# Interleaving the last three batches at the end of an attention phase, on one core of Trainium2

### What does this kernel compute?

```
x = x + L0_attn(layernorm(x))     # 16 query heads, 8 key heads of 16, rope, softmax, W_O
x = x + L0_ffn(layernorm(x))      # 8 experts, top 2 of sigmoid scores + bias, and a shared MLP
x = x + L1_attn(layernorm(x))     # A = sum_s(k/|k| * v); y = (A * q) @ W_out.T + b_out, plus the normed rows
x = x + L1_ffn(layernorm(x))      # ternary weights: w3q @ (sigmoid(w1q x) * (w2q x))

# L0_ffn
logits = X @ gate_w.T
scores = sigmoid(logits); _, idx = top_k(scores + router_bias, 2)
w = scores[idx] / sum(scores[idx])
out = sum_e w_e * (silu(X @ W1[e]) * (X @ W3[e])) @ W2[e]
shared = (silu(X @ sw1.T) * (X @ sw3.T)) @ sw2.T
```

### What does the change do?

Three things change. First, each engine has its own order string for the regular steps (`A_PE`, `A_ACT`, `A_DVE`, `A_POOL`) without empty pieces, and a string of its own for the end (`END_...`), which takes the place of steps 8 to 10: upper-case letters are the units of step 8, lower-case t, w, s those of step 9, r the shared MLP of batch 7, and E, p, q the routers of batches 5, 6 and 7, which are a unit of their own now (`route`). Second, the last batch's output projection and the transposes of its norm go to `bank_p`, which the projections of Q no longer use, and its two parts to `ahT_hi`, `ahT_lo`; the ranks of batch 6 go to `bank_s[1]`. So that these buffers stay whole until batch 7 is done, `ahT` and `wb_hi` change places in SBUF. Third, the down products of `feed` wait for the third split only at block 4 of the first token tile. In the regular steps the order of instructions is the same on every engine; some of them have one wait more (`r_eq_r` of the batch before on ACT's `r_e`, `o_slo` on PE's rank, `o_th` on DVE's choice).

```diff
-PATTERN_A = "ASQAAQAQLTSAATSQSLTSASALQWAAQQAFAWSFWFAFAQFQFAFF"
+A_PE = "AASQAAAAQAATSATSSTSASEALWAAQQAFAFWFAFAQFQFAFF"
+A_ACT = "SQQQLSASQSTAALQAAQQAAWAAQA"
+A_DVE = "AASAAAAAALTSTSESELTESELWWQFWFWFFQFQFFF"
+A_POOL = "QQQLQEEQWE"
+
+END_PE = "ASAAAAATSATATSASAASAASAEWAAAWAsttstwpssswsqrqrrrrr"
+END_ACT = "SSATSAASAAAAAAWAsstsswqrrrr"
+END_DVE = "AAASATAAASATETSSESEEWWWWtststppwwspwspwsqqqrqrrrr"
+END_POOL = "EEWEpwppqqq"
...
-        def phase_a(*streams):
...
-            for step in range(-1, BATCHES + 3):
-                live = {c: stream[c](step - lag) for c, lag in LAGS.items() if 0 <= step - lag < BATCHES}
-                for c in PATTERN_A:
+        def phase_a(order, end, **streams):
+            for step in range(-1, BATCHES):
+                live = {c: streams[c](step - lag) for c, lag in LAGS.items() if c in order and 0 <= step - lag < BATCHES}
+                for c in order:
                     if c in live:
                         next(live[c])
+                assert all(next(rest, False) is False for rest in live.values())
+            late = {"A": ("A", LAST), "T": ("T", LAST - 1), "W": ("W", LAST - 1), "S": ("S", LAST - 2),
+                    "t": ("T", LAST), "w": ("W", LAST), "s": ("S", LAST - 1), "r": ("S", LAST),
+                    "E": ("E", LAST - 2), "p": ("E", LAST - 1), "q": ("E", LAST)}
+            live = {c: streams[n](b) for c, (n, b) in late.items() if n in streams and c in end}
+            for c in end:
+                next(live[c])
...
+        def out_banks(b):
+            return bP if b == LAST else bG
+
+        def normed(b):
+            return (aT_hi, aT_lo) if b == LAST else (bT_hi, bT_lo)
+
         def ranks(b):
-            return (bP if b == LAST else bG)[1][:, 0:NT * EXPERTS + EXPERTS]
+            return {LAST: bP[1], LAST - 1: bS[1]}.get(b, bG[1])[:, 0:NT * EXPERTS + EXPERTS]
...
@@ scalar, shared @@
                     if b < LAST:
+                        if b >= 1:
+                            act.wait_ge(r_eq_r, b)
                         ops.activation(r_e[:, t * EXPERTS:(t + 1) * EXPERTS], bG[0][:, SHID:GW], ACT.Exp, scale=-1.0)
...
@@ vector @@
+            def route(b):
                 if b == LAST:
                     dve.wait_ge(r_e_r, 1)
-                    choose(b)
-                    one_hot(b)
-                    gated(b, 0)
-                    yield
-                    rank(b)
-                    place(b)
+                else:
+                    dve.wait_ge(o_th, at(b, NT, NT))
+                choose(b)
+                yield
+                one_hot(b)
+                yield
+                rank(b)
+                yield
+                place(b)
+                if b == LAST:
                     tile_table()
...
@@ tensor, output @@
                 pe.wait_ge(a_clo, b + 1)
                 if b == 0:
                     pe.wait_ge(wa_lo_r, 3)
-                else:
+                elif b < LAST:
                     pe.wait_ge(o_xs, b)
-                for t in range(NT):
-                    ins = exact(bG[0][:, t * D:(t + 1) * D], lambda k: oT_hi[:, k * S + t * P:k * S + (t + 1) * P],
+                else:
+                    pe.wait_ge(a_ev_act, 3 * BATCHES)
+                    pe.wait_ge(a_ev_dve, 3 * BATCHES)
+                for t in range(NT):
+                    ins = exact(out_banks(b)[0][:, t * D:(t + 1) * D], lambda k: oT_hi[:, k * S + t * P:k * S + (t + 1) * P],
...
-                if b >= 1:
+                if 1 <= b < LAST:
                     pe.wait_ge(r_rk, b)
-                four(bG[1], hB).then_inc(o_ps, 1)
+                four(out_banks(b)[1], hB).then_inc(o_ps, 1)
...
@@ tensor @@
+            def route(b):
+                if b == LAST:
+                    pe.wait_ge(o_lo, b + 1)
+                    for t in range(NT):
+                        ins = two(gates[:, t * EXPERTS:(t + 1) * EXPERTS], *normed(b), t, O_UP, UPW, SHID, GW)
+                    ins.then_inc(o_gate, 1)
+                    yield
+                elif b == LAST - 1:
+                    pe.wait_ge(a_exp, 16 * BATCHES)
+                else:
+                    pe.wait_ge(o_slo, at(b, NT, NT))
+                rank(b)
+                yield
...
@@ tensor, feed @@
-                pe.wait_ge(f_tlo, at(b, 3, 3))
+                pe.wait_ge(f_tlo, at(b, 3, 2))
                 for t in range(NT):
                     for n in range(FCH):
+                        if t == 0 and n == 4:
+                            pe.wait_ge(f_tlo, at(b, 3, 3))
```

More of the change, by code:

```diff
@@ L535, in project @@
                 yield
-                for _ in range(4):
-                    yield
-            def first(b):
-                for _ in range(A_SLOTS["F"]):
-                    yield
-            def attend(b):
-                for _ in range(A_SLOTS["A"]):
-                    yield
-            def tail(b):
-                for _ in range(A_SLOTS["T"]):
-                    yield
             def output(b):
@@ L582, in shared @@
                 yield
-                if b == LAST:
-                    for _ in range(5):
-                        yield
-            phase_a(front, project, first, attend, tail, output, shared)
+            phase_a(A_POOL, END_POOL, L=front, Q=project, W=output, E=shared)
             pool.wait_ge(m_tab, 1)
@@ L744, in output @@
             def output(b):
-                yield
-                yield
-                take(bG[1], bT_hi[:, :], o_ps, b + 1, o_hi)
+                take(out_banks(b)[1], normed(b)[0][:, :], o_ps, b + 1, o_hi)
                 yield
             def shared(b):
-                if b == LAST:
-                    act.wait_ge(o_gate, 1)
-                    act.wait_ge(r_pk_r, b)
-                    ops.activation(r_e[:, :], gates, ACT.Exp, scale=-1.0).then_inc(r_e_r, 1)
                 for t in range(NT):
@@ L765, in shared @@
                     yield
+            def route(b):
+                act.wait_ge(o_gate, 1)
+                act.wait_ge(r_pk_r, b)
+                ops.activation(r_e[:, :], gates, ACT.Exp, scale=-1.0).then_inc(r_e_r, 1)
                 yield
-                yield
-                yield
-            phase_a(front, project, first, attend, tail, output, shared)
+            phase_a(A_ACT, END_ACT, L=front, Q=project, A=attend, T=tail, W=output, S=shared, E=route)
             def tiles():
@@ L975, in attend @@
                     maxima(b, u)
-                    if u % 2:
-                        yield
-                for _ in range(11):
                     yield
@@ L1006, in output @@
                 yield
-                split(bG[1], bT_hi[:, :], bT_lo[:, :], o_hi, b + 1, o_lo)
+                split(out_banks(b)[1], normed(b)[0][:, :], normed(b)[1][:, :], o_hi, b + 1, o_lo)
                 yield
@@ L1484, in shared @@
                 pe.wait_ge(o_lo, b + 1)
+                hi, lo = normed(b)
                 if b == LAST:
[L1486 to L1488 removed]
+                    pe.wait_ge(o_xs, b)
+                    pe.wait_ge(o_slo, at(b, NT, 0))
                 for t in range(NT):
@@ L1516, in shared, with route @@
                 ins.then_inc(o_dn, 1)
-                if b < LAST:
-                    rank(b)
                 yield
+            def route(b):
+                if b == LAST:
+                    pe.wait_ge(o_lo, b + 1)
+                    for t in range(NT):
+                        ins = two(gates[:, t * EXPERTS:(t + 1) * EXPERTS], *normed(b), t, O_UP, UPW, SHID, GW)
+                    ins.then_inc(o_gate, 1)
+                    yield
+                elif b == LAST - 1:
[3 more added lines that the diff above has]
+                rank(b)
                 yield
-            phase_a(front, project, first, attend, tail, output, shared)
+            phase_a(A_PE, END_PE, L=front, Q=project, F=first, A=attend, T=tail, W=output, S=shared, E=route)
             pe.wait_ge(m_tab, 1)
```

76 lines of the change are left out of this document (13 added, 63 removed).

### What does the profiler show before the change?

One profiled execution on the slowest core, in us unless ns is written; L12 is line 12 of the kernel. 1 busy time (PEld: TensorE's weight loads), 2 busy tenths in 40 slices (PEclk: granted clock), 3 DMA queues, 4 the chain that ended last, 5 costly groups with the idle time before them and its releaser, 6 DMA issues.

```text
span 673.3 us, 10458 instructions
## 1 busy us (share of the span) xinstructions
PE 528.7 (79%) x3558; PEld 426.3 (63%) x3558; DVE 404.4 (60%) x981; ACT 292.4 (43%) x617; POOL 281.4 (42%) x417
## 2 busy tenths in 40 slices
PE   2265879889888888887765489999626899999976
PEld 2243445656556565656455489989515798888875
DVE  2353364767677585656443367698334678888643
ACT  2403636373636455361520046755312445455432
POOL 3705152553627264540303354433167666654300
PEclk9556788999999898998996689999857799999988
DMA  8600000020100101010100058733341111100000
GB/s 292 252 0 18 1 8 26 2 63 1 49 17 18 33 1 49 1 48 1 49 0 32 9 150 247 196 111 103 128 139 48 31 40 40 39 27 16 17 17 31
DMA packets 32931, 39.56 MB, mean 59 GB/s; under 512 B 9808, under 2 KB 27728, under 8 KB 32240
## 3 DMA queue, kind: packets, MB, share of 16 engines
q1 hardware_dynamic: 26016, 25.31, 11.1%
q0 software_dynamic: 4432, 9.33, 5.2%
q10 hardware_dynamic: 2432, 4.26, 2.1%
HBM read 27.25 MB, written 11.51 MB: 58 GB/s over the span
## 4 chain that ended last, share of the span: by engine, by line
PE 56%; DVE 18%; ACT 11%; issue 5%; POOL 4%; DMA 4%; ACTq 1%; SPq 0%; DVEq 0%; POOLq 0%
PE bank_c L1395 5%; DVE nmx L966 4%; ACT pT L729 4%; PE bank_p L1295 3%; PE bank_s L1426 3%; PE bank_c L1377 3%; PE bank_s L1295 3%; PE bank_c L1299 3%; PE bank_g L1299 2%; PE bank_c L1301 2%; PE bank_c L1300 2%; PE bank_c L1676 2%; PE bank_g L1301 2%; PE bank_g L1300 2%; PE bank_c L1677 2%
## 5 line engine op out<-in xcount | busy, mean ns | idle before, releaser
L729 ACT ACTIVATE pT<-bank_s 128x512 f32<-128x512 f32 x128 | 69.5, 595 | 42.6 <-PE bank_s L1426 41.9
L966 DVE TENSOR_REDUCE nmx<-bank_c 128x2 f32<-128x512 f32 x80 | 55.1, 689 | 44.9 <-PE bank_c L1395 40.0
L495 POOL TENSOR_TENSOR rt<-raw,rope_sb 128x384 f32<-128x384 f32 x16 | 16.1, 1004 | 121.2 <-ACT raw L668 107.9
L1395 PE MATMUL bank_c<-kT,qT 64*128 64x256 f32 x160 | 43.9, 357 | 24.9 <-DVE nmx L966 20.2
L596 POOL DMA_INDIRECT xt<-h_rows,tb_x x39 | 37.8, 969 | 54.9 <-PE bank_s L1295 37.8
L1395 PEld LDWEIGHTS bank_c<-kT,qT 64*128 64x128 f32 x160 | 26.2, 205 | 50.2 <-DVE nmx L966 36.9
L1426 PE MATMUL bank_s<-qT,kT 64*128 64x512 f32 x128 | 38.8, 529 | 9.8 <-ACT pT L729 5.8
L605 POOL DMA_INDIRECT yg<-y_rows,row x32 | 31.9, 997 | 26.2 <-DMA y_rows<-yt 17.7
L907 DVE TENSOR_TENSOR mh_lo<-bank_s,mh_hi 128x512 fp32r<-128x512 f32 (+1 forms) x42 | 27.3, 651 | 23.0 <-issue 16.2
L1377 PE MATMUL bank_c<-pT,vv 128*32 128x256 f32 x512 | 37.8, 416 | 1.3 <-ACT pT L729 1.2
L580 POOL DMA_INDIRECT row_ids<-tok,pos x32 | 32.0, 999 | 9.2 <-issue 8.6
(11 more groups left out here) (303 smaller groups left out, 1768.6 us busy)
## 6 DMA issues: line engine op xcount, KB each, us to landing
y_rows<-yt SPq DMA_DIRECT2D x39, 128.0 KB
we_raw<-in_w_e SPq DMA_DIRECT2D x4, 1216.0 KB, 13.5
t<-in_tern ACTq DMA_DIRECT2D x9, 256.0 KB
xL<-in_x SPq DMA_DIRECT2D x8, 256.0 KB, 2.9
xW<-in_x SPq DMA_DIRECT2D x8, 256.0 KB, 2.7
h_rows<-hB SPq DMA_DIRECT2D x8, 256.0 KB
x_mid<-xW SPq DMA_DIRECT2D x8, 256.0 KB, 2.1
xB<-x_mid SPq DMA_DIRECT2D x8, 256.0 KB
```

The lines of the kernel that those rows point to most:

```text
L729: ops.activation(probs(a, h, tc), bS[h], ACT.Exp).then_inc(a_exp, 1)
L966: ops.tensor_reduce(dst, first_bank(u).rearrange("p (st n) -> p st n", st=NT), AX.X, ALU.max, negate=True).then_inc(a_max, 1)
L1395: ins = nc.tensor.matmul(first_bank(u)[:, st * S:(st + 1) * S], qT[r, q0:q0 + P], kT[r, a * S:(a + 1) * S], start=True, stop=True)
```

### How fast was the old version?

| | us |
|---|---|
| runs (3): median | 671.54 |
| runs: lowest, highest | 669.90, 671.72 |
| the profiled execution | 675.1 |
| its span | 673.3 |
| PE busy in the span | 528.7 (79%) |
| DVE busy | 404.4 (60%) |
| ACT busy | 292.4 (43%) |
| POOL busy | 281.4 (42%) |
| share of PE in the chain that ended last | 56% |

### What was predicted before the run?

No engine bounds the stretch before the experts, but a chain across engines; PE bounds the second layer. Savings of 6.2 (pos forward) and 3.3 (down products) sum to 9.5 us, from the median 671.54 to 662.0; range 657.5 to 667.5.

### What happened to the run time?

Change in run time: -1.2%.

The changed kernel took 661.89 us in the median of 4 runs (660.63 to 662.59), the kernel before 671.33 beside it: a ratio of 0.9881 (95% interval 0.9838 to 0.9923). Run again in another series it gave 0.9879 (0.9835 to 0.9923, median 662.40). By the ratios it is 8 us faster (5 to 11); the medians lie 9.4 and 8.4 us apart. The profiled execution of the changed kernel took 661.37 us with a span of 659.5.

What follows compares the result with a forecast made beforehand.

Steps and rivals of the forecast that it cites:

- `pos` forward: End of attention phase: batch 7's row numbers come 6.2 us sooner, 4.4 at the low clock to 7.2 at the high.
- Front of the stretch: From about 306.5 us to batch 7's first score step: 0.2 us later, at 322.9 in place of 322.73.
- Score steps: Batch 7's eight score steps: 13.8 us in place of 13.58, 0.2 longer, with batch 6's projection ahead of the sixth.
- rival 4: Slower: the clock stays low from 313 to 362 and costs 13.0 us on the chain; 674 us, chance 0.05.
- Up product of batch 6: From batch 7's last score step to batch 6's first up product: 3.05 us in place of 2.74, 0.3 longer.
- From there to the gates: From batch 6's first up product to batch 7's gate products: 16.8 us in place of 21.71, 4.9 less.
- Gates to `pos`: From batch 7's gates to its row numbers: 6.0 us at the high clock, 8.3 at the low, before 9.0.
- Down products: Second layer: eight of 24 matmuls no longer wait for the third split; 3.3 us saved, 2.3 to 4.1.
- Added waits: Regular steps: the extra waits on ACT, PE and DVE cost 0 us, 2.8 at most.
- rival 1: Low clock through the router at the end of the attention phase: 7.3 us saved, 664.2 us, chance 0.24.
- Rival 2: Gain stays in the front: batch 6's scatters still hold the queue, last landing loses some 3 us; 665, chance 0.08.
- Rival 3: Batch 7's split of oT still comes late, its projection gains nothing, only the second layer's saving remains; 668.2 us, chance 0.08.

Runs made afterwards that it cites:

- second execution of the old order: The kernel before with only the split wait added (down products wait for the third fT_lo ahead of their ninth matmul): 0.9935, median 665.47 us.
- the run with all the matmuls: The changed kernel with unread matmuls in the most of PE's idle times and the last batch's row numbers ahead of its first gating: 0.981, median 657.02 us.
- the first try of the late projection: The changed kernel with batch 7's projection and norm put behind all of batch 6's work, batch 6's rank product also moved to the front: 0.9988, median 669.17 us.

### Why was the prediction right, point by point?

The time was right, 662.0 against 661.89 and 662.40, and with it the direction; but two of its terms were off, and they nearly balance: by the runs, bringing `pos` forward gave 4.5 in place of 6.2, and the down products 4.4 in place of 3.3. That the sum came out within half a microsecond is luck in part, since each of these is known to some 2.5 us only.

- *Front of the stretch, +0.2.* 41.45 to 42.22 against 40.98 and 42.15 in the old order: within the spread between executions.
- *Score steps, +0.2: wrong, +1.7 to +3.1.* This is the step that failed. I priced a step by ACT's 1.09 and a hand-over of 0.64, which holds at the high clock. I had seen that down products of batch 5 moved away from the front of the first score step, and counted only that they would no longer be in the way. They had been PE's work there, and batch 5's second up product, which also moved forward, had been PE's work ahead of them: PE is busy 2.48 us of the 7 ahead of the first step, in place of 5.68, with idle times of 1.97 and 2.57.

  The clock fell in the old order too, behind the 1.68 us wait for `nmx` (0.52 from 313.5 to 317), which I had not counted when I wrote that no such idle time stood ahead of the dip; but PE then worked through the up product, and the clock was at 1.00 again from 317 on, ahead of the steps and in them. The second execution of the old order shows the same, 0.50 from 308 to 314 and 1.00 from 315, with the first step at 318.66. In the new order most of the first four steps runs at 0.50.

  What gets longer is less the score products (0.3 a step, the price that I gave them in rival 4) than what stands between them: nine down products take 2.2 us (321.59 to 323.81) and sixteen value products 1.9 (324.53 to 326.39), and with a score product that is more than ACT's part of a step. The first four steps take 10.02 us, in the run with all the matmuls 6.79. In seven executions of the new order without added matmuls around the steps the eight took 15.2 to 16.6; with the gaps nearly full, 13.4. Where the fall comes differs between executions: behind the first of the two idle times in the changed kernel (314.7), behind the second in the first try of the late projection (318.5). The added matmuls show that it is the clock that costs this; whether putting the up product back would be enough was not tried.
- *Up product of batch 6, +0.3.* 2.94 to 2.95 in place of 2.74: +0.2.
- *From there to the gates, 16.8.* The link of 4.46 came as forecast (342.94 - 338.48); the split of `oT` follows the second gating at once. Measured 17.6 to 18.0, in the changed kernel with PE at 0.60 and 0.54 in the two windows from 348 to 356, and 16.65 to 16.68 in three executions where it was 1.00 there. What I left out is that the down products of batch 6, which I used to fill PE's gaps, take twice as long at the low clock: `hB` was ready at 353.2, and its transposes came behind them at 353.86. From there to the gates it was 2.47, where I had 2.05 for the high clock.
- *Gates to `pos`, 6.0 at the high clock, 8.3 at the low.* 5.6 to 5.9 at the high clock, against 5.8 when counted to the start of `pos`. The number was right; but the rank order does not give its 0.7 at any clock, as I wrote. At the high clock it gave 0.0 to 0.3, since the gating is early already. At the low clock it is there: 8.08 in the first try of the late projection, with 0.50 from 360 to 368, in place of 8.82.
- *`pos` forward.* 6.2 forecast; the distances give 3.2 to 3.5 against the one profile before, 5.9 to 6.2 against the second of the old order, and the runs 4.5 (1.9 to 7.1). Against the first profile the difference is about what was lost in the score steps; the second profile of the old order was itself 2.7 us slower, in the front and on the way to the gates. I had called the prediction wrong if `pos` moves by less than 4 us. Against the first profile it does (3.3), against the second and by the median of the runs it doesn't, and the interval of the runs takes in both; so this sign decides nothing.
- *Down products, 3.3.* The six regular batches gave 0.2 each (0.24 forecast). The end, from the last `qb` to the end of the span, took 37.3 and 38.6 with one wait, 34.2 to 35.9 with two: 2.7 on the means of those two and of ten executions, where I had 1.7. The runs say 4.4 (2.0 to 6.7) on the kernel before.
- *Added waits, 0.* The changed kernel's last regular steps repeat in 36.81 and 36.83 us, those of the kernel with the split only, which has none of these waits, in 36.73 and 36.77: at most 0.1 a step. (The profile of the kernel before has 38.03 and 38.07 there, without these waits, so a single profile can be 1.3 off.)

*The rivals.* The low clock came (rival 1's condition) but not through the router: 0.50 in the first score steps, 1.00 at the gates. The rule that I had weighed, from the Trainium skill (TensorE: Matmul & The Clock Gate, "A second HAM failure mode: psum-queue depth-cycling"), agrees with the traces that short idle times are enough for a fall. The section speaks of a clock that goes back and forth between its two levels, and that is what the traces show; I had made of it a stay at the low level up to the rank product. It does not say where PE recovers, and here that decided which of the forecast's terms it took. Rival 2 is out: 19.34 us from `pos` to the experts in place of 19.0, a landing of 6.89 in place of 6.59, and batch 7's `r_m` starts 1.05 us behind the fourth scatter of batch 6. Rival 3 is out by the projection at 347.51, rival 4 by the sum of the table.

The prediction carried the 3.6 us by which its profiled execution stood above the median through to the end. That was right: the second profile of the same order was 5.2 us earlier at batch 6's `nmT`.

### What carries over to other kernels?

When an order string moves matmuls away from in front of a chain of small steps, ask not only what they delayed but what they did for the clock: here they closed PE's idle times and brought the clock back before the steps, and without them four steps in a row ran at the low level. Work that fills PE under another engine's norm paid twice here, once for itself and once in the clock of what follows; and matmuls that nothing reads, sized to end before the wait does, kept the clock where there was no work to move. Take the price of a stage from two executions if you can, and measure from a mark that the change can't move.

### What was not expected of the hardware?

- The clock stayed at 0.50 from 320 to 328 us though PE was busy 7.13 of these 8 us; it had fallen behind the idle time of 1.97 us (0.78 from 313 to 316), and 2.57 us more of idle time followed. In the old order the same score steps, 322.73 to 330.90 with PE busy 5.93 of 8.17 us, ran at 1.00.
- Idle time of 0.96 us ahead of the first score step and 0.38 behind it was followed by a fall two microseconds later (0.95 from 322 to 324, 0.50 from 324 to 326), after 22 us at 1.00; with 0.25 ahead of it and none behind, in the run with all the matmuls, it stayed at 1.00.
- In the second layer the way from the first `qb` to the third took 36.1 us in two executions (the kernel before, the changed one run again), 33.2 to 33.5 in six and 34.3 and 35.6 in two others, though nothing was changed there but the split wait, which stands in both groups; the changed kernel shows a clock of 0.51 from 520 to 525 in its longer execution and 1.00 in the other. So up to 2.9 us in a single profile belong to no edit. What decides it was not tried.
